# One decoder layer: context gates computed tokens first, bfloat16 decay logs, expert units in pairs

**Profile.** The page is one execution under the profiler, slowest core; times in us unless marked ns, Lnnn a source line. Parts: engine busy times, 40 slices in busy tenths (PEclk is TensorE's granted clock), DMA queues, the critical chain, the costliest instruction groups (busy, mean ns, idle before and its releaser), DMA issues.

```text
span 294.9 us, 6183 instructions
## 1 busy us (share of the span) xinstructions
PE 269.5 (91%) x2134; PEld 219.0 (74%) x2134; DVE 202.1 (69%) x515; ACT 146.6 (50%) x287; POOL 107.6 (37%) x185
## 2 busy tenths in 40 slices
PE   7759999999999998899997898698999999999992
PEld 2557869687786956677776676587788888888881
DVE  3786998898988894774459356523897575555754
ACT  3265867759586756455563555626412222222220
POOL 5201122141414090113554356821004535545352
PEclk9979999999999999999997799869999999999997
DMA  7994000000000000000000000000000010010101
GB/s 208 358 345 165 1 3 0 0 0 0 1 0 0 0 2 0 2 0 3 2 0 2 1 2 1 2 0 0 2 1 0 2 37 2 0 36 0 36 0 36
DMA packets 8004, 9.23 MB, mean 31 GB/s; under 512 B 816, under 2 KB 6192, under 8 KB 7856
## 3 DMA queue, kind: packets, MB, share of 16 engines
q1 hardware_dynamic: 7552, 8.57, 9.0%
q10 hardware_dynamic: 432, 0.39, 0.4%
HBM read 7.91 MB, written 1.05 MB: 30 GB/s over the span
## 4 chain that ended last, share of the span: by engine, by line
PE 53%; issue 16%; DVE 15%; ACT 6%; POOL 4%; DMA 2%; SPq 2%; POOLq 0%; DVEq 0%; ACTq 0%
PE ps L1236 17%; PE ps L1243 12%; PE ps L1155 4%; PE ps L1119 3%; DMA x_res<-in_x 2%; PE ps L1132 2%; POOL rs L295 2%; PE ps L1169 2%; PE ps L1122 1%; PE ps L1282 1%; PE ps L955 1%; DVE g_max L621 1%; PE ps L957 1%; DVE g_sub L829 1%; PE ps L1120 1%
## 5 line engine op out<-in xcount | busy, mean ns | idle before, releaser
L548 ACT ACTIVATE g_sub<-ps 128x512 f32<-128x512 f32 x40 | 23.9, 598 | 62.0 <-PE ps L1236 61.8
L357 POOL TENSOR_TENSOR g_exp<-g_exp 128x512 f32<-128x512 f32 x27 | 34.3, 1272 | 55.1 <-DVE g_exp L911 55.1
L829 DVE TENSOR_TENSOR g_sub<-ps,g_sub 128x512 f32<-128x512 f32 x40 | 27.5, 688 | 31.8 <-ACT g_sub L548 26.4
L1243 PEld LDWEIGHTS ps<-we_d_s,g_sub 128*128 128x128 f32 x320 | 42.5, 197 | 5.4 <-issue 1.2
L1243 PE MATMUL ps<-we_d_s,g_sub 128*128 128x128 f32 x320 | 43.9, 283 | 0.9 <-DVE g_sub L829 0.6
L408 ACT ACTIVATE xn<-x_res,nb,rs 128x128 f32<-128x128 f32 (+1 forms) x48 | 20.5, 485 | 13.9 <-POOL nb L296 13.8
L293 POOL TENSOR_TENSOR nb<-mv,minus 128x2 f32<-128x2 f32 x24 | 5.3, 220 | 58.0 <-DVE mv L583 49.3
L448 ACT COPY eT<-ps 128x1024 f32<-128x1024 f32 x16 | 16.3, 1020 | 14.0 <-PE ps L1080 14.0
L911 DVE TENSOR_TENSOR g_exp<-ps,ctxT_s 128x512 f32<-128x512 f32 x32 | 21.8, 682 | 1.4 <-PE ps L1243 0.7
L495 ACT ACTIVATE decay<-ps 128x384 f32<-128x384 f32 x32 | 15.8, 495 | 13.2 <-PE ps L1123 12.7
L1236 PE MATMUL ps<-x_hi,we_g_hi 128*128 (+1 forms) x40 | 19.4, 484 | 2.5 <-DVE g_sub L829 2.5
(11 more groups left out here) (210 smaller groups left out, 652.6 us busy)
## 6 DMA issues: line engine op xcount, KB each, us to landing
ctxT_s<-in_ctxT SPq DMA_DIRECT2D x1, 1024.0 KB, 8.7
out<-x_res SPq DMA_DIRECT2D x4, 256.0 KB, 2.3
x_res<-in_x SPq DMA_DIRECT2D x1, 768.0 KB, 7.1
we_g_s<-in_we_g SPq DMA_DIRECT2D x1, 640.0 KB, 5.2
we_u_s<-in_we_u SPq DMA_DIRECT2D x1, 640.0 KB, 6.3
we_d_s<-in_we_d SPq DMA_DIRECT2D x1, 640.0 KB, 7.4
wg<-in_wgT SPq DMA_DIRECT2D x1, 512.0 KB, 4.1
qblk_s<-in_qblk SPq DMA_DIRECT2D x1, 512.0 KB, 4.5
```

What stands on the lines that cost most here:

```text
L357: pool.tensor_tensor(acc[:], acc[:] if e > 1 else yw[0][:], yw[e % 2][:], ALU.add).then_inc(acc_p, 1)
L548: act.activation(si[par][:], halves(ps0, par), ACT.Silu).then_inc(si_a, 1)
L829: tt(hh[par][:], halves(ps1, par), si[par][:], ALU.mult).then_inc(hh_v, 1)
L1243: ins = mm(ps[:, m * P:(m + 1) * P], hh[e % 2][:, m * P:(m + 1) * P], we_d[:, e, :], start=(m == 0 and not add), stop=True, skip_group_che ...
```

**Timings so far.**

| what | value |
|---|---|
| median of three runs | 299.81 us (295.87 to 304.76) |
| profiled execution | 296.67 us, span 294.9 us |
| TensorE matmul busy | 269.5 us (91%), 2134 records |
| VectorE, ScalarE, GpSimd busy | 202.1, 146.6, 107.6 us |
| chain that ended last | PE 53%, issue 16%, DVE 15%, ACT 6%, POOL 4% |
| attention, 50 to 65 us | PE busy 14.36 of 15 us, DVE 13.35, granted clock 1.00 |
| mixing, 140 to 155 us | PE busy 15.00 of 15 us, DVE 8.09, ACT 8.91, POOL 8.11, clock 1.00 |
| mixing, 155 to 170 us | PE busy 12.50 of 15 us, clock 0.77 |
| end of mixing, 185 to 200 us | PE busy 12.50 of 15 us, clock 0.77 |
| experts, 245 to 260 us | PE busy 15.00 of 15 us, DVE 9.36, POOL 6.82, clock 1.00 |
| router's 32 matmul records | from 203.26 us, 3.81 us |

**Task.**

```python
x = x + attn(layernorm(x))             # step 1: latent attention, 16 heads, 64 latents
x = x + mix(layernorm(x), ctx, ctx)    # step 2: q = layernorm(x); k = v = ctx
x = x + ffn(layernorm(x))              # step 3: 8 routed experts, top 2, and 2 shared ones

# step 1, per batch
gates = softmax((x @ W_g.T).reshape(B, T, H, L) * scale)
weighted = einsum('bhld,bthl->bthd', attn, gates); out = weighted @ W_p.T

# step 2, per batch and head (4 heads of 32)
ig = concat(q, k, v) @ igate_kernel + igate_bias
fg = concat(q, k, v) @ fgate_kernel + fgate_bias
log_f = log_sigmoid(fg);  cs = concat(0, cumsum(log_f))
log_d = where(tri, (cs - cs.T)[1:, 1:] + ig.T, neg)
m = max(log_d, axis=-1);  d = exp(log_d - m)
c = q @ (k.T / sqrt(dh)) * d
n = maximum(sum(c, axis=-1), exp(-m));  h = c / (n + eps) @ v
h = h * rsqrt(mean(h * h) + 1e-6) * (1 + rms_scale)

# step 3
scores = softmax(x @ gate_w.T); topk_w, topk_idx = top_k(scores, 2)   # with a capacity of 640
comb[n, e] = the kept weight of token n for expert e
y = sum_e comb[:, e] * ((silu(x @ we_gate[e].T) * (x @ we_up[e].T)) @ we_down[e].T)
out = y + shared(x)
```

**Modification.** Five things are changed together.

1. The mixing gates of a batch are computed tokens first as soon as its `qT` is there, 8 columns wide (`gates_of`), copied into `gT`, and each group is transposed once into rows (`gate_rows`). In the attention step these matmuls run in each step from t = 2; TensorE's loop over the attention steps is written out.
2. The running maximum is replaced by a second scan that gives `m_row` directly from `logf` and the gate rows. The negated rows and the difference of the two key halves are split into three bfloat16 parts (`neg3`, `dif3`), the second on GpSimd; the key's own term enters as the bias of ScalarE's exp (`giT`). A decay log is then three bfloat16 matmuls. The second group's rows are made in pieces over mixing steps 2, 3 and 4.
3. The router's logits are computed 8 columns wide, batch by batch, as `xT` becomes ready.
4. Experts go in pairs: up, up, then the two downs of the pair before; `hh` has four buffers instead of two. The first hidden products are moved ahead of other VectorE work.
5. At the end, VectorE adds the seventh expert of the last block itself, so that GpSimd sums one less.

```diff
@@ -116,7 +116,8 @@
         we_parts = [[sb(f"we_{w}_{p}", [P, E + NSH, P], F32R) for p in ("hi", "lo")] for w in ("g", "u")]
         x_hi, x_lo = sb("x_hi", [C, B * T], F32R), sb("x_lo", [C, B * T], F32R)
         gate_w = sb("gate_w_s", [C, 96])
-        kq, kk, kv = (sb(n, [C, B, 2 * BH]) for n in ("kq_s", "kk_s", "kv_s"))
+        kq, kk, kv = (sb(n, [C, 2 * BH]) for n in ("kq_s", "kk_s", "kv_s"))
+        gT = sb("gT", [P, TT, 2 * BH])
         gate_bias = sb("gate_bias_s", [2 * BH, 1])
         ident, ident_b = sb("ident_s", [P, P]), sb("ident_b", [P, P], BF16)
         cos, sin = sb("cos", [C, P]), sb("sin", [C, P])
...
@@ -156,12 +157,13 @@
 
 
         gr = [sb(f"gr{i}", [2 * BH, T]) for i in range(2)]
-        f_abs, f_exp, f_log, f_min = (wg[0:2 * BH, i * T:(i + 1) * T] for i in range(4))
-        logf, cs, zeros, gi, top, m_row, em = (sb(n, [BH, T]) for n in ("logf", "cs", "zeros_r", "gi", "top", "m_row", "em"))
-        neg = sb("neg", [BH, T])
-        neg2 = [sb(f"neg2_{i}", [2 * BH, T + P], F32R) for i in range(2)]
-        gi2 = [sb(f"gi2_{i}", [2 * BH, T], F32R) for i in range(2)]
-        emT = sb("emT", [P, TT, BH])
+        f_abs, f_exp, f_log = (wg[0:2 * BH, i * T:(i + 1) * T] for i in range(3))
+        logf, cs, zeros, gi, m_row, em = (sb(n, [BH, T]) for n in ("logf", "cs", "zeros_r", "gi", "m_row", "em"))
+        neg, neg_r = sb("neg", [BH, T + P]), sb("neg_r", [BH, T + P])
+        dif, dif_r, dif_b = sb("dif", [BH, P]), sb("dif_r", [BH, P]), sb("dif_b", [BH, P], BF16)
+        neg3 = [sb(f"neg3_{i}", [3 * BH, T + P], BF16) for i in range(2)]
+        dif3 = [sb(f"dif3_{i}", [3 * BH, P], BF16) for i in range(2)]
+        emT, giT = sb("emT", [P, TT, BH]), sb("giT", [P, BH])
 
...
@@ -183,7 +185,7 @@
         ohb, carry = sb("ohb", [P, E, NT], BF16), sb("carry", [P, E, NT])
 
         si = [g_sub[:, 0, BLK * P * i:BLK * P * (i + 1)] for i in range(2)]
-        hh = [g_sub[:, 1, BLK * P * i:BLK * P * (i + 1)] for i in range(2)]
+        hh = [g_sub[:, 1, 0:BLK * P], g_sub[:, 1, BLK * P:2 * BLK * P], g_exp[:, 1, BLK * P:2 * BLK * P], s_work[:, 2, 0:BLK * P]]
...
@@ -325,6 +330,26 @@
             attn_step(B - 2, nxt=False)
             for w, (hi, lo) in zip((we_g, we_u), we_parts):
                 pool.tensor_tensor(lo[:], w[:], hi[:].bitcast(F32), ALU.subtract).then_inc(we_p, 1)
+
+            def key_rows(i):
+                pool.wait_ge(cs_v, i + 1)
+                if i:
+                    pool.wait_ge(giT_mm, i)
+                pool.tensor_tensor(gi[:], gr[i][0:BH, :], cs[:], ALU.subtract).then_inc(gi_p, 1)
+                pool.wait_ge(gi_p, i + 1)
+                own.step(pool.tensor_tensor(dif[:], gi[:, P:T], gi[:, 0:P], ALU.subtract))
+                own.step(pool.tensor_copy(dif_b[:], dif[:]))
+                own.count(pool.tensor_copy(dif3[i][0:BH, :], dif_b[:]))
+                own.step(pool.tensor_tensor(dif_r[:], dif[:], dif_b[:], ALU.subtract))
+
+            def key_low(i):
+                own.step(pool.tensor_copy(dif_b[:], dif_r[:]))
+                own.step(pool.tensor_copy(dif3[i][BH:2 * BH, :], dif_b[:]))
+                pool.tensor_tensor(dif3[i][2 * BH:3 * BH, :], dif_r[:], dif_b[:], ALU.subtract).then_inc(dif_p, 1)
+                pool.wait_ge(dif_p, i + 1)
+
+            key_rows(0)
+            key_low(0)
             attn_step(B - 1, front=False, nxt=False)
...
@@ -346,6 +371,10 @@
 
             for t in range(B + 3):
                 mix_step(t)
+                if t == 3:
+                    key_rows(1)
+                if t == 4:
+                    key_low(1)
 
             def sum_experts(k, first, experts=E):
                 for e in range(1, experts):
@@ -359,7 +388,7 @@
             sum_experts(0, True)
             with pool.Fori(1, NB - 1) as k:
                 sum_experts(k, False)
-            sum_experts(NB - 1, False, E - 1)
+            sum_experts(NB - 1, False, E - 2)
 
...
@@ -371,12 +400,21 @@
             for dst, src in mask_loads:
                 act.dma_start(dst[:], a[src]).then_inc(mask_ld, 16)
 
-            def log_forget(i):
-
+            def copy_gates(b):
+                act.wait_ge(gt_mm, b + 1)
+                if isinstance(b, int) and b >= GROUPS[1][0]:
+                    act.wait_ge(gates_mm, 1)
+                act.copy(gT[:].rearrange("p n (g b h) -> p (n g) b h", g=2, b=B)[:, :, bass.ds(b, 1), :],
+                         gates_ps.rearrange("p (a o h) -> p a o h", o=1, h=NH)).then_inc(gT_a, 1)
+
+            def gate_rows(i):
+
+                act.wait_ge(gates_mm, i + 1)
+                act.wait_ge(rows_ld, 16 * len(rows_loads))
+                act.activation(gr[i][:], group_rows, ACT.Identity, bias=gate_bias[:]).then_inc(gr_a, 1)
+
+            def log_parts(i):
                 f = slice(BH, 2 * BH)
-                act.wait_ge(gates_mm, i + 1)
-                act.wait_ge(rows_ld, 16 * len(rows_loads) + 16)
-                act.activation(gr[i][:], group_rows, ACT.Identity, bias=gate_bias[:]).then_inc(gr_a, 1)
                 act.wait_ge(gr_a, i + 1)
                 own.step(act.activation(f_abs[f, :], gr[i][f, :], ACT.Abs))
...
@@ -443,6 +481,15 @@
                     copy_qT(t - 2)
                 if front and tail:
                     exp_gates(t, 0, False)
+                if q:
+                    copy_gates(t - 2)
+
+                def copy_pT():
+                    act.wait_ge(pt_mm, t + 1)
+                    if tail:
+                        act.wait_ge(at_mm, t)
+                    act.copy(pT[:], ps1[:]).then_inc(pT_a, 1)
+
                 def copy_eT(n, ps):
                     act.wait_ge(et_mm, 2 * t + n + 1)
                     act.copy(eT[:, :, n * P:(n + 1) * P], ps[:].rearrange("p (h t) -> p h t", h=HP)).then_inc(eT_a, 1)
@@ -452,17 +499,17 @@
                     act.wait_ge(g_mm, 2 * t + 2)
                     copy_xnT(t + 1)
                 elif front:
+                    copy_pT()
+                    gate_rows(0)
+                    log_parts(0)
                     exp_gates(t, 1, False)
-                    log_forget(0)
                 if front:
                     if tail:
                         act.wait_ge(wt_mm, t)
                     if gates_first:
                         copy_eT(0, ps0)
-                    act.wait_ge(pt_mm, t + 1)
-                    if tail:
-                        act.wait_ge(at_mm, t)
-                    act.copy(pT[:], ps1[:]).then_inc(pT_a, 1)
+                    if nxt:
+                        copy_pT()
                     if not gates_first:
                         copy_eT(0, ps0)
...
@@ -492,7 +539,19 @@
                 act.wait_ge(d_mm, NH * b + h + 1)
                 if b:
                     act.wait_ge(c_v, NH * (b - 1) + h + 1)
-                act.activation(decay[:, h, :], halves(ps0, h)[:, 0:T + P], ACT.Exp).then_inc(d_a, 1)
+                act.wait_ge(giT_a, group_of(b) + 1)
+                act.activation(decay[:, h, :], halves(ps0, h)[:, 0:T + P], ACT.Exp, bias=giT[:, NH * b + h:NH * b + h + 1]).then_inc(d_a, 1)
+
+            group_cols = lambda i: slice(NH * GROUPS[i][0], NH * GROUPS[i][-1] + NH)
...
@@ -503,32 +562,38 @@
                 act.copy(ss, ps3[:, T:2 * T]).then_inc(hs_a, 1)
 
             def mix_step(t, after=None):
+                if 1 <= t <= 2:
+                    copy_gates(B - 3 + t)
                 if t < B:
                     decays(t, 2)
                     decays(t, 3)
+                if t == 2:
+                    gate_rows(1)
                 if t >= 4:
                     normalise(t - 4, rs3, nb3, xn3, rs3_p, xn3_a)
                 if 1 <= t <= B:
                     evacuate(t - 1)
+                if t == 2:
+                    log_parts(1)
                 if t + 1 < B:
                     decays(t + 1, 0)
                     decays(t + 1, 1)
                 if after:
                     after()
-                if 1 <= t <= 2:
-                    copy_q_last(B - 3 + t)
                 if t == 1:
-                    normalise(B - 1, rs2, nb2, xn2, rs2_p, xn2_a)
-                if t == 3:
-                    log_forget(1)
+                    copy_q_last(B - 1)
+                if t == 4:
+                    exp_m(1)
                 if t >= 4:
                     copy_xT(t - 4)
                 if t == 4:
-                    exp_m(1)
...
-                mix_step(t)
-
+            copy_q_last(B - 2)
+            normalise(B - 1, rs2, nb2, xn2, rs2_p, xn2_a)
             def silu(n, par):
                 act.wait_ge(gu_mm, n + 1)
                 if not (isinstance(n, int) and n < 2):
...
@@ -700,33 +768,28 @@
 
             f = slice(BH, 2 * BH)
 
-            def forget_min(i):
-                dve.wait_ge(gr_a, i + 1)
-                own.step(dve.tensor_scalar(f_min[f, :], gr[i][f, :], 0.0, None, ALU.min))
-
-            def running_max(i):
+            def scan_rows(i):
 
                 dve.wait_ge(flog_a, i + 1)
```

(214 more changed lines are left out.)

108 lines of the change are left out of this document (63 added, 45 removed).

**After the run.** New time over old: 0.967, so faster.

The changed kernel took 291.24 us (median of four runs, 287.52 to 295.98) against 299.62 us before (295.87 to 304.76). The ratio is 0.967, with a 95% interval of 0.959 to 0.975: faster by 3.3%. The profiled execution took 287.52 us, its span is 285.7 us (before: 294.9 us).

What follows compares the result with a forecast made beforehand. TensorE, busy 91% of the span, was taken to bound the kernel almost everywhere. Decay logs 8, waits 5.5 and router 0.6, less 1 for adds, gave 13 us off 299.8, stated as 286.5 us, range 279 to 294.

Steps and rivals of the forecast that it cites:

- the decay logs: Mixing: three bfloat16 matmuls take 0.45 to 0.55 us a head instead of 0.75, saving 8 us on TensorE's path.
- waits and slow clock: Around mixing: two long TensorE waits with slow stretches, about 4.4 and 5.0 us, go; 4 us returned, 5.5 us left.
- the way to a slower kernel: Attention steps grow 3.7 us, row wait 1 us, adds cost 1 us, slow clock eats mixing's gain: 306 us; slower 0.03.
- The waits that come back: Mixing: faster steps meet the chain through VectorE and GpSimd sooner, so 4 us of the saved waits is returned.
- The mixing gates: Attention steps: 0.75 us a batch, 6.0 us in all, plus 0.8 us transposes, replacing about 7.2 us; nothing counted.
- The first half: Gates: no gain in work, and 3.7 us of it enters attention steps that are already full.
- The second half: Behind attention: gate rows come earlier, but scans and bfloat16 splits end about when TensorE wants them; nothing counted for the stage.
- The wait of 2.50 us for the first hidden product: End of mixing: with the first hidden product put ahead, TensorE's 2.50 us wait for it should go.
- The router's records: Router: its columns save about 0.6 us.
- A unit in a full block: Expert blocks: pairing changes no matmul in a full stage.
- the longer chain of adds at the end: End of the kernel: the longer tail of adds costs about 1 us.

**Why the prediction was right in its total and wrong in its steps.**

I forecast 286.5 us, in a range of 279 to 294, and faster by over 2%. The kernel took 291.24 us, ratio 0.967. Of 13 us forecast, 8 to 10 came. The direction held, but three of the steps behind it did not, and that the total still fell into the range is in part luck: the decay logs took 4 us more work away than forecast, and of the 5.5 us forecast from waits and slow clock nothing came. (Two slips of arithmetic are small beside this: 4.4 and 5.0 less 4 is 5.4 and not 5.5, and 13 off 299.8 is 286.8.)

**The main cause of the measured 3.3%.** TensorE is busy 91% of the span, and its path is about 9 us shorter at full clock, and no clock was lost in exchange: span times mean granted clock fell from 285 us to 276 us, while the mean clock was 0.966 in both profiled executions. The gain goes with two long waits of TensorE that are gone, 1.77 us for the second gate group's rows from VectorE and 2.50 us for the first hidden product (SiLU times `up` of the first shared expert, made by VectorE), each with a stretch at half clock behind it. All of it lies late: up to the scores of mixing step 5 the changed kernel is 1.0 us behind, and the 9.2 us of span and that 1.0 us are gained from there on. Parts of the change were tried one at a time:

- With those rows made late again, by VectorE's row work put back as one block into mixing step 4, the changed kernel took 299.06 us, ratio 0.989: two thirds of the gain were lost. GpSimd stood idle for the rows in that run too, so this is not the price of VectorE's block alone.
- Moving only the first hidden product ahead, in the kernel before, gave 1.05% (297.95 us, ratio 0.990).
- The bfloat16 decay logs shorten the path: with every one issued twice in the changed kernel, span times clock rose from 276 to 283 us. But they bring no time that could be measured: that same kernel took 290.64 us against 291.24, ratio 0.967 in both cases, and the kernel before with three of the five matmuls of each log left out took 301.0 us in the shortest of its runs, against 299.7 to 301.3, with a mean clock of 0.931.

Whether these parts add up exactly was not tried, and the pairing of the experts was not undone in any run.

**The decay logs (forecast: 0.45 to 0.55 us each, 8 us, all on the path).** The mechanism was right and the size too small: 0.35 us from one to the next instead of 0.75 us, about 12 us of work less. What failed is the step from work to time. I priced work at full clock and took the clock of mixing as given; slow stretches that eat the gain stood in the prediction only as the way to a slower kernel. The clock is not given: less work opened gaps, and after gaps the granted clock fell from its level of 2.4 GHz to 1.2 GHz (0.79 from 144 to 152 us and from 158 to 166 us, where with every log issued twice it was 1.00 from 134 to 200 us).

**The waits that come back (forecast: the two long waits and the slow clock behind them cost 9.4 us, and 4 us of that return as new waits).** The 4 us was too small. The two long waits took 4.3 us with them, and between 106 and 200 us waits of 5.7 us more came, the largest of them 1.99 us for ScalarE's copy behind the gate rows, 0.76 us for GpSimd's key rows, 1.09 us for ScalarE's copy of a batch's gates and, for ScalarE's three copies out of PSUM, 0.35 to 0.37 us in most mixing steps, where two short decay logs no longer cover them, and 1.12 us in mixing step 2, where the change itself put the logs ahead and nothing covers them. The slow clock (length of the slow stretches times what is missing to 1.00) cost 6.7 us before and 6.7 us after. So of the 9.4 us that the two places cost, nothing was left over in TensorE's timeline, rather than 5.5 us. That the new waits cost time through the clock was then shown by the changed kernel with matmuls on constants in its waits: no useful work less, ratio 0.951 instead of 0.967, clock 0.976 to 0.983 instead of 0.957 and 0.966.

The Trainium skill, in "TensorE: Matmul & The Clock Gate" under "What's actually happening", says that the throttled state is the default and that activity of TensorE releases it. The filled waits agree in part: with matmuls in them the clock stayed at 1.00 from 144 to 152 us and from 158 to 166 us, where it had been 0.79, but it still fell near 125 and 179 us. The kernel before with shortened logs does not fit as simply: from 156 to 188 us TensorE was busy 30.07 of 32 us and its clock was 0.53. Being busy in the profile's sense was not enough there.

**The mixing gates, made batch by batch inside the attention steps (forecast: no gain, no loss; 3.7 us into those steps, returned behind them).** The first half was right: a step grew from 12.86 to 13.71 us, 4.2 us in five steps, 0.81 us per batch of gates; without the gates of the first five batches the step fell back to 12.87 us and the kernel to 283.61 us, ratio 0.945. The written-out loop had no part in it. The second half was wrong: of the 5.4 us of matmuls taken from behind the last attention step only 2.8 us came back up to the last batch's heads, because the row work behind the gates held up ScalarE's copies for the projection (1.99 us) and GpSimd's key rows came 0.76 us late, and TensorE then ran at half clock up to 127 us. The scores of the first batch started 2.2 us later than before, not at the same time.

**The hidden product, the router and the experts.** The wait of 2.50 us for the first hidden product went as forecast. The router's records take 0.36 us for four, so 2.9 us in all instead of 3.6 us: 0.7 us where I forecast 0.6. A unit in a full block takes 2.27 us in both kernels, as forecast, and the longer chain of adds at the end costs 1.0 us, as forecast.

**What to carry to other kernels.**

Price a saving on TensorE together with the granted clock of the stretch that it falls in: read span times mean clock beside the span, and ask which gaps the shorter work opens. Where the path is full of small waits, look first for the block on a slower engine that opens the longest gap, and have its result ready earlier; here late rows cost 2.2% and a late hidden product 1.05%, while about 7 us less matmul work in the kernel before, with both waits left, brought no time. If gaps remain, matmuls on constants in a free PSUM bank, about as long as the wait, gave 1.6% here.

**What was not expected of the hardware.**

- Twice the matmuls of every decay log for the same time: 96 added records, 10.6 us of added work, 290.64 against 291.24 us (ratio 0.967 in both cases), as the clock rose from 0.957 and 0.966 to between 0.971 and 0.988.
- The length of a wait does not tell whether the clock falls. It fell behind waits of 1.1 to 2.5 us, but in the changed kernel also at 160.5 us, behind waits of only 0.36 and 0.46 us, while it stayed at 1.00 behind waits of 0.83 and 0.96 us (117 and 123 us, kernel before) and behind the wait of 1.13 us in the kernel with every log issued twice.
- How long it stayed down differed as well: 7 us behind the wait of 1.77 us in the kernel before and behind the same wait in the kernel with the hidden product ahead (where it fell once more, 3 to 4 us later, for another 7 us), but about 30 us behind a wait of 2.18 us in the kernel before with shortened logs, although TensorE was busy for most of it. Nothing here shows what sets that length. It is part of why the runs of one kernel differ by up to 3%: in the four of the changed kernel the span went from 285.7 to 294.2 us as the mean clock went from 0.966 to 0.931.
- Four float32 matmuls with 8 columns and 128 x 128 weights take 0.81 us of TensorE's timeline (each of their weight loads shows with 0.19 us), and the old form took 0.9 us a batch (5.4 us for six). Making a product narrower this way saved next to nothing.
